# Attention scores from high and low parts of query and key, in three fp32r passes

**Trace summary.** The page is one execution under the profiler, slowest core; times in us unless marked ns, Lnnn a source line. Parts: engine busy times, 40 slices in busy tenths (PEclk is TensorE's granted clock), DMA queues, the critical chain, the costliest instruction groups (busy, mean ns, idle before and its releaser), DMA issues. The chain is left out here.

```text
span 908.2 us, 16151 instructions; the slowest of 8 cores (903.7 to 908.2 us)
## 1 busy us (share of the span) xinstructions
PE 838.1 (92%) x4988; PEld 692.1 (76%) x4988; DVE 617.8 (68%) x1311; ACT 589.4 (65%) x1342; POOL 500.0 (55%) x642
## 2 busy tenths in 40 slices
PE   7968999999879999996899999999999999999997
PEld 4336888888657788755788888888898888988776
DVE  4544566566544998678788797887978879765431
ACT  4955676676535666485676868768687686863542
POOL 0113445555314866226877786777877868776300
PEclk9999999999989999998999999999999999999999
DMA  7020664111032422043111012020021201000000
GB/s 232 0 64 14 175 186 145 47 48 47 1 84 49 80 71 58 11 136 104 54 23 55 1 24 67 24 66 2 25 66 25 65 2 35 1 13 1 1 1 12
DMA packets 20419, 48.04 MB, mean 53 GB/s; under 512 B 4688, under 2 KB 8272, under 8 KB 19440
## 3 DMA queue, kind: packets, MB, share of 16 engines
q1 hardware_dynamic: 20336, 47.02, 19.3%
HBM read 46.68 MB, written 0.33 MB: 52 GB/s over the span
## 5 line engine op out<-in xcount | busy, mean ns | idle before, releaser
L2177 POOL TENSOR_TENSOR dl_sides<-dl_sides,dl_dec 128x512 f32<-128x512 f32 x112 | 140.4, 1254 | 73.0 <-PE dl_k L1600 72.9
L1600 PE MATMUL dl_k<-dl_sides 128*128 128x128 f32 (+1 forms) x896 | 111.4, 277 | 2.2 <-POOL dl_sides L2177 1.2
L1600 PEld LDWEIGHTS dl_k<-dl_sides 128*128 128x128 f32 x896 | 107.9, 194 | 4.4 <-POOL dl_sides L2177 1.4
L783 POOL TENSOR_TENSOR att_prob<-att_prob,att_inv 128x128 f32<-128x128 f32 (+1 forms) x64 | 44.7, 720 | 84.3 <-DVE att_inv L814 84.3
L1564 PE MATMUL dl_a<-XN_part,dl_w_part 128*128 128x512 f32 (+2 forms) x360 | 79.3, 357 | 10.5 <-DVE dl_yq L1979 8.6
L1872 ACT ACTIVATE dl_z<-dl_t 64x128 f32<-64x128 f32 x192 | 52.1, 271 | 33.3 <-PE dl_t L1626 29.7
L2058 DVE TENSOR_TENSOR dl_tm<-dl_tm,dl_t 128x256 f32<-128x256 f32 x112 | 46.6, 416 | 36.3 <-PE dl_t L1635 35.0
L1564 PEld LDWEIGHTS dl_a<-XN_part,dl_w_part 128*128 128x128 f32 x360 | 55.7, 191 | 20.3 <-DVE dl_yq L1979 10.2
L1152 POOL TENSOR_TENSOR moe_up_part<-moe_up,moe_up_part 128x512 fp32r<-128x512 f32 x25 | 35.9, 1436 | 57.7 <-ACT moe_up_part L1093 57.7
L1626 PEld LDWEIGHTS dl_t<-dl_tm,dl_mt 128*128 128x128 f32 x384 | 47.8, 190 | 15.9 <-issue 10.8
L1626 PE MATMUL dl_t<-dl_tm,dl_mt 128*128 128x128 f32 x384 | 53.2, 280 | 4.7 <-ACT dl_ts L1859 4.0
(11 more groups left out here) (350 smaller groups left out, 2305.4 us busy)
## 6 DMA issues: line engine op xcount, KB each, us to landing
dw_proj<-in_delta_w SPq DMA_DIRECT2D x8, 1152.0 KB, 7.2
att_w<-in_attn_w SPq DMA_DIRECT2D x16, 512.0 KB, 4.6
moe_up<-in_ff_up SPq DMA_DIRECT2D x5, 1024.0 KB, 8.2
dl_beta<-beta_rows SPq DMA_DIRECT2D x16, 256.0 KB, 4.7
moe_down<-in_ff_down SPq DMA_DIRECT2D x5, 512.0 KB, 9.2
dw_out<-in_delta_w SPq DMA_DIRECT2D x8, 256.0 KB, 7.2
moe_share<-route_rows SPq DMA_DIRECT2D x8, 256.0 KB, 4.2
moe_up<-in_ff_up SPq DMA_DIRECT2D x1, 1280.0 KB, 9.3
```

Source lines behind the costliest of these rows:

```text
L783: nc.gpsimd.tensor_tensor(part, part, inv[:, u % 2, i:i + 1].broadcast_to([P, (i + 1) * P]), ALU.mult).then_inc(normed.sem, 1)
L1600: mm = nc.tensor.matmul(bank_k[b][:, c * CH:c * CH + reads * HALF], ks[p][:, at], second, start=True, stop=True)
L2177: nc.gpsimd.tensor_tensor(both, both, bcast(d.rearrange("p n two -> p two n"), 3, half), ALU.mult).then_inc(b_kd.sem, 1)
```

**Timings so far.**

| what | value |
|---|---|
| time, median of 3 runs | 909.28 us (908.51 to 911.39) |
| the profiled execution's own time | 909.97 us |
| its span on the slowest core (core 1) | 908.2 us |
| spans of all cores | 903.7 to 908.2 us |
| busy TensorE / VectorE / ScalarE / GpSimd, of the span | 838.1 (92%) / 617.8 (68%) / 589.4 (65%) / 500.0 (55%) us |
| attention units on core 1 | from about 76 to 250 us |
| busy in 152 to 163 us: TensorE / VectorE / ScalarE / GpSimd | 11.00 / 6.64 / 7.58 / 5.62 us of 11.00 |
| granted TensorE clock in 152 to 163 us | 1.00 |

**Task.**

```python
x = rmsnorm(hidden_states, ln1_w)
q = jnp.einsum('bsh,dh->bsd', x, q_w).reshape(b, s, NH, QHD)[..., :NOPE]
kv = jnp.einsum('bsh,dh->bsd', x, kv_w)
k = kv[..., :NH * NOPE].reshape(b, s, NH, NOPE)
v = kv[..., NH * NOPE:NH * (NOPE + VD)].reshape(b, s, NH, VD)
scores = jnp.einsum('bqnd,bknd->bnqk', q, k) * scale
scores = jnp.where(causal, scores, -1000000000.0)
p = jax.nn.softmax(scores, axis=-1)
attn = jnp.einsum('bnqk,bknd->bqnd', p, v).reshape(b, s, NH * VD)
attn_out = jnp.einsum('bsd,hd->bsh', attn, o_w)
hid = hidden_states + attn_out
```

**Change tried.** The query and the key are each kept as a high part (written by ScalarE, rounded to fp32r) and a low part (written by VectorE, new operations `query_low` and `key_low`). The scores are computed from them in three fp32r passes. q, k and the parts of the attention output have one buffer instead of two, with waits to match. VectorE's addition to HID is split in two places. The norm at the start of the stage uses other scratch tiles.

```diff
-        o_parts = [sb(f"o_part{n}", [P, 2, T], F32R) for n in range(2)]
-        q, k = (sb(n, [P, 2, T]) for n in ("q", "k"))
+        o_parts = [sb(f"o_part{n}", [P, T], F32R) for n in range(2)]
+        q_parts, k_parts = ([sb(f"{m}_part{n}", [P, T], F32R) for n in range(2)] for m in ("q", "k"))
+        mean_squares = sb("mean_squares", [P, T])
...
-        norm = Norm(nc, K, signals, "ln1", X, HID, True, EPS5, (q[:], k[:, 0], k[:, 1], prob[:, 0]),
+        norm = Norm(nc, K, signals, "ln1", X, HID, True, EPS5, (XN, prob[:, 0], prob[:, 1], mean_squares[:]),
...
# TensorE, project(u, m)
+                    if m == 2:
+                        pe.wait_ge(*qk_got_low.at(u, 1))
+                    if m == 0 and u:
+                        pe.wait_ge(*qk_got_low.at(u - 1))
# TensorE, score(u, i)
                         pe.wait_ge(*got.at(u, 2))
+                        pe.wait_ge(*qk_got_low.at(u))
                     pe.wait_ge(*expd.at(0, n - 1))
-                    nc.tensor.matmul(ps_s[n % 2][:, 0:(i + 1) * P], q[:, u % 2, i * P:(i + 1) * P], k[:, u % 2, 0:(i + 1) * P],
-                                     start=True, stop=True).then_inc(scored.sem, 1)
+                    for w, x in PARTS:
+                        mm = nc.tensor.matmul(ps_s[n % 2][:, 0:(i + 1) * P], q_parts[w][:, i * P:(i + 1) * P], k_parts[x][:, 0:(i + 1) * P],
+                                              start=w + x == 0, stop=(w, x) == PARTS[-1])
+                    mm.then_inc(scored.sem, 1)
# ScalarE, take(u, m): the high parts
-                        act.wait_ge(*scored.at(u - 2))
-                        a = nc.scalar.activation(q[:, u % 2, :], src[:], ACT.Copy, scale=-ATTN_SCALE)
+                        act.wait_ge(*scored.at(u - 1))
+                        a = nc.scalar.activation(q_parts[0][:], src[:], ACT.Copy, scale=-ATTN_SCALE)
...
-                        a = nc.scalar.activation(k[:, u % 2, :], src[:], ACT.Copy)
+                        act.wait_ge(*scored.at(u - 1))
+                        a = nc.scalar.activation(k_parts[0][:], src[:], ACT.Copy)
# ScalarE out(u) and VectorE low(u)
-                    act.wait_ge(*o_lin.at(u - 2))
+                    act.wait_ge(*o_lin.at(u - 1))
...
# VectorE
+                def query_low(u):
+                    dve.wait_ge(*got.at(u, 1))
+                    dve.wait_ge(*scored.at(u - 1))
+                    nc.vector.scalar_tensor_tensor(q_parts[1][:], ps_lin[3 * u % 2][:], -ATTN_SCALE, q_parts[0][:].bitcast(F32), ALU.mult, ALU.subtract).then_inc(qk_got_low.sem, 1)
+                def key_low(u):
+                    dve.wait_ge(*got.at(u, 2))
+                    dve.wait_ge(*scored.at(u - 1))
+                    nc.vector.tensor_tensor(k_parts[1][:], ps_lin[(3 * u + 1) % 2][:], k_parts[0][:].bitcast(F32), ALU.subtract).then_inc(qk_got_low.sem, 1)
...
# VectorE, unit(u)
+                if first:
+                    query_low(u)
+                    key_low(u)
...
                 keep(u, 1)
                 invert(u, 3)
+                if more:
+                    query_low(u + 1)
                 if not first:
-                    add(u - 1)
+                    add(u - 1, (0,))
+                if more:
+                    key_low(u + 1)
                 keep(u, 2)
+                if not first:
+                    add(u - 1, (1,))
                 keep(u, 3)
```

More of the change, by code:

```diff
@@ L513, in attention_stage @@
         v_high, v_low = tally("v_high", 1), tally("v_low", 1)
-        spread_high, got_low = tally("spread_high", QT), tally("got_low", 1)
+        spread_high, got_low, qk_got_low = tally("spread_high", QT), tally("got_low", 1), tally("qk_got_low", 2)
         o_lin, added = tally("o_lin", KC), tally("added", KC)
-        norm = Norm(nc, K, signals, "ln1", X, HID, True, EPS5, (q[:], k[:, 0], k[:, 1], prob[:, 0]),
+        norm = Norm(nc, K, signals, "ln1", X, HID, True, EPS5, (XN, prob[:, 0], prob[:, 1], mean_squares[:]),
                     ps_s + ps_t + [ps_pv], parts=parts, then=(XN, EPS6, V_LN1))
@@ L605, in output @@
                     for w, x in PARTS:
-                        mm = nc.tensor.matmul(ps_o[:], wo_parts[w][:, u % 2, c * P:(c + 1) * P], o_parts[x][:, u % 2, :], start=w + x == 0, stop=(w, x) == PARTS[-1])
+                        mm = nc.tensor.matmul(ps_o[:], wo_parts[w][:, u % 2, c * P:(c + 1) * P], o_parts[x][:], start=w + x == 0, stop=(w, x) == PARTS[-1])
                     mm.then_inc(o_lin.sem, 1)
@@ L705, in out @@
                     act.wait_ge(*pv_done.at(u))
-                    act.wait_ge(*o_lin.at(u - 2))
-                    nc.scalar.activation(o_parts[0][:, u % 2, :], ps_pv[:], ACT.Copy).then_inc(o_high.sem, 1)
+                    act.wait_ge(*o_lin.at(u - 1))
+                    nc.scalar.activation(o_parts[0][:], ps_pv[:], ACT.Copy).then_inc(o_high.sem, 1)
                 if first:
@@ L834, in low, with add @@
                     dve.wait_ge(*o_high.at(u))
[L835 to L839, removed]
+                    dve.wait_ge(*o_lin.at(u - 1))
+                    nc.vector.tensor_tensor(o_parts[1][:], ps_pv[:], o_parts[0][:].bitcast(F32), ALU.subtract).then_inc(o_low.sem, 1)
+                def query_low(u):
[6 more added lines that the diff above has]
+                    nc.vector.tensor_tensor(k_parts[1][:], ps_lin[(3 * u + 1) % 2][:], k_parts[0][:].bitcast(F32), ALU.subtract).then_inc(qk_got_low.sem, 1)
+                def add(u, which=range(KC)):
+                    for c in which:
                         dve.wait_ge(*o_lin.at(u, c + 1))
```

**After the run.** Run time stayed within half a per cent, up by 0.37%.

| | kernel before | changed kernel |
|---|---|---|
| time, median of 13 runs each | 909.12 us | 912.22 us |
| ratio to the kernel before | | 1.0037, 95% interval 1.0026 to 1.0049 |
| mean span of a core (30 executions before, 12 after) | 904.7 us | 907.5 us |
| mean granted TensorE clock over the same cores | 0.9845 | 0.9815 |
| profiled execution, slowest core | 908.2 us | 909.9 us |

The change costs 3.1 us. (Executions in which a whole die ran at a lower clock are left out of the ratios and of the means over cores.) The 30 executions of the kernel before were taken beside the first four experiments.

The account below looks back on a forecast made before the run. TensorE's ordered queue in the attention stage was taken as the bound: 0.3 us of new waiting less 0.15 us saved, times 16, adds 2.4 us to 909.3 us, giving 911.7 us, range 907.3 to 915.2.

Parts of the forecast that it names:

- TensorE sets the pace in the attention stage: Attention stage: TensorE is busy through each 10.78 us unit (one head); anything longer on its queue is paid about 16 times.
- The query's low part, put ahead of the first addition: Each unit, VectorE: it delays the addition that the second output matmul waits for, 0.3 us of new TensorE waiting.
- The chain: Within a unit: query's high part done at 158.13, low part about 158.85, addition 159.5, seen by TensorE at 159.6 us.
- TensorE's old arrival at the output matmuls: TensorE in a unit: the second output started at 159.27 us in the kernel before, against 159.6 us forecast.
- Three fp32r passes cost 0.15 us a unit less: Scores on TensorE: 2.02 us a unit as fp32, tripled passes about the same; 0.15 us less was taken.
- The price: Score passes priced by the values product: 12 fp32r matmuls of the same widths, 2.06 us a unit.
- The key's low part and the one-buffer tiles: Each unit: key's low part ends near 160.6, before the next scores at 161.91 us; tiles free long before they are rewritten.
- The sum: Whole kernel: 0.3 us new waiting less 0.15 us saved, times 16, is 2.4 us on 909.3 us.
- The strongest way to the other side: Attention units: passes save 0.25 us each, addition hides, 905.3 us; faster by over 0.3% had chance 0.15.

Follow-up runs that it names:

- the first four experiments: Changed kernel with addition ahead of query's low part 906.81 us, with one fp32 score product 910.84, with last-unit fillers 906.95; kernel before with those fillers 909.0 us.

**Why the prediction was right in its time and incomplete in its sum.**

The forecast was 911.7 us, 2.4 us more; measured were 912.22 us, 3.1 us more, a ratio of 1.0037 (1.0026 to 1.0049), which is slower by just over 0.3%.

- **TensorE sets the pace in the attention stage, so its queue is what to add up.** Held. VectorE got 21.9 us more work in the stage, and with the same work in another order the kernel was 5.4 us faster than with the change as made, and faster than the kernel before (906.81 for 909.12 us); the added work fits in its idle time.
- **The query's low part, put ahead of the first addition, makes TensorE wait 0.3 us a unit for the one output bank.** The mechanism held and is the main cause of the added time. It was 0.38 us (0.63 for 0.25 us between the two groups), 5.3 us in 14 units in the profile's list of waits. The chain had the parts foreseen, each a hundredth or two longer: 0.61 us for the copy of the query's high part, 0.69 us for the low part, 0.68 us for the addition. What the prediction missed is that the wait grows as the scores get faster. It set the end of the chain against TensorE's old arrival at the output matmuls, and the faster scores bring TensorE there 0.27 us sooner. With the scores computed again as one fp32 product and the rest of the change kept, the wait was 0.24 us; with three passes it was 0.38 us. With the addition put ahead of the query's low part, and nothing else changed, the first to the last score took 162.2 us instead of 166.4 us, and the kernel 906.81 instead of 912.22 us. Of the 5.3 us of waiting about 1.3 us then came back as another wait, in every second unit, for GpSimd's low parts of the value weights.
- **Three fp32r passes cost 0.15 us a unit less than the fp32 product.** The right sign, mis-sized: 0.24 us by the timeline. The price was taken from the values product, 12 matmuls in 2.06 us behind fp32 scores. The same product takes 1.88 us behind three-pass scores and 2.05 us again with fp32 scores put back, so 0.18 us of that price belonged to the scores ahead of it. The two wide scores went from 1.55 to 1.27 us; the two narrow ones, with the values product behind them, from 2.53 to 2.57 us and gained nothing. Swapping only the passes moved the time from the first to the last score from 168.0 to 166.4 us; the rest of their gain went into the longer wait. The Trainium skill, FP8 and Floating Point Precision, "TensorE Precision Notes", says that true fp32 takes 4 passes through the array. Three passes for four would be three quarters of the time, an estimate from this figure of the Trainium skill: the 1.27 us for 1.55 us of the two wide scores (0.82) agree in direction, the two narrow ones do not.
- **The key's low part and the one-buffer tiles cost nothing.** Held for all units but the first: in the later units the list of waits has none of TensorE for the key's low part or for a score's tile, and the kernel with the addition put first has the same buffers and the shortest time from the first to the last score. In the first unit the first score does wait for the key's low part, once, and comes 0.3 us later.
- **The sum, (0.3 - 0.15) x 16 = 2.4 us.** The wait of 5.3 us less the passes' saving of about 3.7 us gave 1.6 us from the first to the last score (164.8 to 166.4 us). Another 0.3 us came ahead of the first score (16.45 to 16.76 us from the start of the norm on TensorE), where on core 1 the first unit's low part of the key ends at 76.11 + 0.69 = 76.80 us and the first score starts at 76.90; no kernel without that wait was run. That is 1.9 us on the queue where 2.4 us were forecast. The step of the forecast that failed is the one that took the added time of TensorE's queue as all of the added time. That 911.7 us came within 0.5 us of the measured time is in part luck: the wait and the saving were both taken too small, which cancels in part, and a cost that was left out made up the rest.
- **What the sum left out: the granted clock.** The mean clock fell from 0.9845 to 0.9815, and over the runs of the kernel before a core took 5.6 us more for each 0.01 less, so about 1.7 us come from it by this slope; in the profiled executions the time from the last score to the end of the stage grew by 1.2 us on average (14.1 to 15.3 us). Cores with a mean clock of 0.986 or more took 903.3 us before and 905.0 us after, 1.7 us more, near the 1.9 us of the queue. The clock falls around the last unit of the stage, where TensorE idles four times (1.98, 1.46, 1.41 and 0.78 us) before and after the change alike. What changed is when that happens: the kernel before, delayed by 2.1 us of filler matmuls in a middle unit and otherwise untouched, had as long at half clock there (13.7 us a core, the changed kernel 13.2, the kernel before 8.1) and took 914.58 us, 4.9 us more. Filler matmuls in those idle times took the changed kernel from 912.22 to 906.95 us; in the kernel before they changed next to nothing (909.0 us).
- **The strongest way to the other side**, three passes saving 0.25 us and a hidden addition, 905.3 us: the saving was real, the addition was not hidden. With it first the kernel took 906.81 us, 1.5 us above that way.

So of 3.1 us, about 1.9 us are the new wait for the addition less what the passes save, and the rest, 1.2 to 1.7 us by the two readings above, goes with the lower clock at the stage's end. That a delay alone brings this low clock was shown. The traces also show what the place is counted from. On every core the clock falls once shortly ahead of the attention units, and the first score follows 4.6 to 6.2 us behind. The time from that fall to the last score splits the cores of each kernel: in the kernel before, those at 170.4 to 170.6 us had 13.3 us to the end of the stage and those at 169.7 to 170.0 us 14.7 to 15.0 us; in the changed kernel, those at 171.5 to 171.7 us had 13.3 to 13.5 us and those at 172.0 to 172.5 us 15.2 to 16.3 us. Six of its eight cores are in the longer group, as are seven of eight of the kernel before once it is delayed. This is read from one profiled execution of each kernel; why the clock falls at just these moments stays open. The Trainium skill, TensorE: Matmul & The Clock Gate, "The HAM clock gate", says that the gate's measuring is free-running and does not reset when a kernel starts. The traces agree as far as they go: the fall ahead of the units comes at 69.1 to 73.2 us of a core's span, not at one fixed time.

**What to carry to other kernels.**

When an engine with idle time gets new work, its busy share does not tell the cost: look for the operation on its queue that the pacing engine waits for next (here the addition that frees the only output bank), and put the new work behind it. That order was worth 5.4 us, more than the whole change cost: 4.2 us in the units, the rest with a higher clock. Expect another, smaller wait to come up in place of the one removed; here it took about 1.3 us back.

A saving on the pacing engine ahead of a wait is not added to the wait as if the two were independent: as long as what is waited for comes no sooner, the saving turns into more waiting. Here the wait grew from 0.24 to 0.38 us when the scores got faster.

Two versions that differ by 2 us can differ by as much again through the granted clock, so compare the clock by core and the length of the changed stretch before the total is read as the worth of an edit; a kernel with the same delay and no other change tells the two apart.

**What the runs showed of the hardware that was not expected.**

- A delay of 2.1 us in the middle of a stage with TensorE fully busy cost 4.9 us of time, and 19 filler matmuls in the idle times of the stage's last unit took 5.3 us off the changed kernel and 0.1 us off the kernel before.
- At half clock the last values product took 3.76 us for 2.11 us and an output group 1.65 us for 0.96 us; the waits between them did not change by a hundredth.
- As three fp32r passes for one fp32 product, the 384- and 512-wide scores together got faster (1.55 to 1.27 us to the next group's start). The 128- and 256-wide ones did not: 0.47 to 0.69 us to the start of the values product, which then took 0.18 us less, so 2.53 to 2.57 us with it.
- The same last unit took from 13.3 to 16.3 us on different cores of one execution, split by the time since that core's clock had fallen ahead of the attention units (171.7 us or less, 172.0 us or more).
